# Layer 1 edge stage of a two-layer graph network: where the inverse root, the normalisation and the edge vectors are made

**Profiler page.** One profiled execution on the slowest core, in us unless ns is written; L12 is line 12 of the kernel. 1 busy time (PEld: TensorE's weight loads), 2 busy tenths in 40 slices (PEclk: granted clock), 3 DMA queues, 4 the chain that ended last, 5 costly groups with the idle time before them and its releaser, 6 DMA issues. The chain is left out here.

```text
span 2937.5 us, 68880 instructions
## 1 busy us (share of the span) xinstructions
PE 2408.2 (82%) x14998; PEld 2023.7 (69%) x14998; DVE 2288.2 (78%) x9604; ACT 1778.5 (61%) x4904; POOL 2382.6 (81%) x2287
## 2 busy tenths in 40 slices
PE   2320888888887588888888759999999999999997
PEld 1110677777776467777777648888888888888886
DVE  7980455555544599999999749999999999999998
ACT  1210444444444244444444439999999999999998
POOL 6776678788876588888888659999999999999997
PEclk9999999999999799999999979999999999999999
DMA  5880688888877355555555476666666666666664
GB/s 205 354 333 6 149 203 201 194 203 200 202 187 177 69 86 85 82 86 83 85 85 83 59 133 231 226 226 226 225 226 226 226 226 226 226 227 223 227 227 166
DMA packets 401149, 521.96 MB, mean 178 GB/s; under 512 B 174666, under 2 KB 256848, under 8 KB 401104
## 3 DMA queue, kind: packets, MB, share of 16 engines
q1 hardware_dynamic: 317936, 453.21, 46.6%
q0 software_dynamic: 81536, 67.80, 17.3%
q10 hardware_dynamic: 1632, 0.46, 0.1%
HBM read 263.43 MB, written 257.40 MB: 177 GB/s over the span
## 5 line engine op out<-in xcount | busy, mean ns | idle before, releaser
L1364 PE MATMUL pair<-n1w,n_x1T 128*128 128x192 f32 (+2 forms) x2352 | 406.2, 322 | 0.0
L1425 ACT ACTIVATE n_x<-n_y,n_shift,n_rstd 128x160 f32<-128x160 f32 x784 | 344.1, 509 | 96.9 <-POOL n_shift L1313 96.8
L930 POOL DMA_INDIRECT d_agg<-g_total,g_rows x196 | 315.9, 1612 | 88.4 <-issue 68.6
L584 POOL DMA_INDIRECT d_agg<-total,rows x196 | 313.5, 1599 | 89.7 <-issue 53.1
L1364 PE MATMUL pair<-n0w,n_xT 128*128 128x160 f32 (+3 forms) x2352 | 365.7, 305 | 2.6 <-DVE n_y L1475 1.8
L1364 PEld LDWEIGHTS pair<-n1w,n_x1T 128*128 128x128 f32 x2352 | 348.8, 191 | 21.4
L1364 PEld LDWEIGHTS pair<-n0w,n_xT 128*128 128x128 f32 x2352 | 338.9, 191 | 13.7 <-ACT n_xT L1416 3.5
L1311 POOL TENSOR_TENSOR n_rstd<-n_var,n_half 128x8 f32<-128x8 f32 (+1 forms) x199 | 323.9, 1627 | 27.6 <-DVE n_var L1466 25.1
L1434 ACT ACTIVATE n_res<-n_z,n_shift,n_rstd 128x160 f32<-128x160 f32 x784 | 344.1, 512 | 2.8 <-POOL n_shift L1313 2.8
L1326 POOL TENSOR_TENSOR n_b<-n_b,n_x 128x640 f32<-128x640 f32 x196 | 302.5, 1544 | 15.4
L1387 PE MATMUL pair<-n_s,ident 128*128 128x384 f32 x784 | 285.4, 486 | 0.0
(11 more groups left out here) (199 smaller groups left out, 6510.9 us busy)
## 6 DMA issues: line engine op xcount, KB each, us to landing
d_agg<-zero SPq DMA_DIRECT2D x196, 384.0 KB
n_s<-d_agg SPq DMA_DIRECT2D x196, 384.0 KB, 4.1
d_agg<-zero SPq DMA_DIRECT2D x98, 644.0 KB, 3.5
n_s<-d_agg SPq DMA_DIRECT2D x196, 322.0 KB, 3.6
n_x<-in_x SPq DMA_DIRECT2D x196, 320.0 KB, 3.0
out<-n_res SPq DMA_DIRECT2D x196, 320.0 KB, 2.2
d_ybase<-yb SPq DMA_DIRECT2D x98, 160.0 KB
g_yb<-d_ybase SPq DMA_DIRECT2D x98, 160.0 KB, 2.2
```

The lines of the kernel that those rows point to most:

```text
L584: pool.indirect_dma_start(t["agg0"], at, total[:, q.h, j, :], None, compute_op=ALU.add).then_inc(s[f"sc{q.h}"], 16)
L930: pool.indirect_dma_start(t["agg1"], at, total[:, q.h, j, :], None, compute_op=ALU.add).then_inc(s[f"sc{q.h}"], 16)
L1364: return pe.matmul(o[:, d, c0:c0 + width], xTs[:, chunk * P:chunk * P + P], w[:, at:at + width], start=start, stop=stop, skip_group_check= ...
L1425: ins = act.activation(x1[:, q.h3, j, :], y[:, q.h, j, :], ACT.Identity, bias=shift[:, q.h, J + j:J + j + 1], scale=rstd[:, q.h, J + j:J + ...
```

**Starting point.**

| what | value |
|---|---|
| time, median of 3 | 2957.05 us (2953.22 to 2960.68) |
| the profiled execution's own time | 2939.31 us |
| its span in the trace | 2937.5 us |
| busy shares | PE 82%, DVE 78%, POOL 81%, ACT 61% |
| busy in 400 us within `edges1` (1250 to 1650 us) | PE 343.69, DVE 368.56, ACT 191.87, POOL 326.86 us |
| DMA share, granted clock in these 400 us | 0.51, 1.00 |

**Computes.**

```python
def _layernorm(x, axis=-1, eps=1e-05):
    m = jnp.mean(x, axis=axis, keepdims=True)
    v = jnp.var(x, axis=axis, keepdims=True)
    return (x - m) / jnp.sqrt(v + eps)
...
            h_s = s @ lin1_ws * a * _inv(S_IN)
            h_v = jnp.einsum('nci,cd->ndi', v, lin1_wv) * a[:, :, None] * _inv(V_IN)
            hid = jax.nn.silu(edge_scalars @ fc_w1 * _inv(R))
            w = hid @ fc_w2 * _inv(FC_HID)
            w1, w2, w3, w4, w5 = jnp.split(w, [64, 128, 160, 192], axis=-1)
            es = h_s[edge_src]
            ev = h_v[edge_src]
            e0 = edge_attr[:, :1]
            e1 = edge_attr[:, 1:4]
            m_s1 = w1 * es * e0
            m_s2 = w4 * jnp.einsum('eci,ei->ec', ev, e1) * _inv(3)
            m_v1 = (w2 * es)[:, :, None] * e1[:, None, :]
            m_v2 = w3[:, :, None] * ev * e0[:, :, None]
            m_v3 = w5[:, :, None] * jnp.cross(ev, e1[:, None, :]) * _inv(2)
...
    x = _layernorm(x + _L0_gnn_ref(x, ...), axis=-1)
    x = _layernorm(x + _L1_gnn_ref(x, ...), axis=-1)
```

**Change tried.** POOL's power is gone. DVE now takes the inverse root of three pairs (six columns) at once, by a seed from the bits of the float and three steps of Newton's iteration, each step an instruction of 128x6 that waits for the one before. The product of root and source attribute (`ra`) and the shift (`off`) come from the same part. ACT makes x1 from y by four activations with scale and bias, a pass ahead of the pass in which PE turns it; DVE's four normalising instructions go. y has six buffers in place of two, and gathers, loads and `layer0` run two pairs further ahead. The rearranged edge attributes `ye` come straight from transfers, in three transfers a pair where there were two, and DVE's three copies go. PE's order changes: `turn` comes before `network1` and `out`.

```diff
-        keep("a_src", [P, TILES])
+        keep("a_src", [P, TILES + 2])
...
-        half = sb("g_half", [P, 4])
-        e4 = sb("g_e4", [P, 2, 2, 4])
+        neg = sb("g_neg", [P, 6])
+        seed = sb("g_seed", [P, 6], I32)
+        sq = sb("g_sq", [P, 6])
+        t1 = sb("g_t1", [P, 6])
+        r1 = sb("g_r1", [P, 6])
+        r2 = sb("g_r2", [P, 6])
         e64 = sb("g_e64", [P, 2, 2, 64])
-        ye = sb("g_ye", [P, 2, 2, 6])
+        ye = sb("g_ye", [P, 6, 2, 6])
         al = sb("g_al", [P, 2])
-        y = sb("g_y", [P, 2, 2, FEAT])
+        y = sb("g_y", [P, 6, 2, FEAT])
         stats = sb("g_stats", [P, 2, 6])
-        mv = sb("g_mv", [P, 2, 2, 2])
-        var = sb("g_var", [P, 2, 2])
-        rstd = sb("g_rstd", [P, 2, 2])
-        ra = sb("g_ra", [P, 2])
+        mv = sb("g_mv", [P, 6, 2])
+        var = sb("g_var", [P, 6])
+        rstd = sb("g_rstd", [P, 6])
+        ra = sb("g_ra", [P, 2, 3, 2])
+        off = sb("g_off", [P, 2, 3, 2])
...
                 def load_edges(q):
                     if not first(q, 2):
-                        sp.wait_ge(s["ye"], q.g - 1)
                         sp.wait_ge(s["eTp"], q.g - 1)
                     if last(q):
                         sp.wait_ge(s["pad"], 1)
-                    for name, to in (("edge_attr_4", e4), ("edge_attr_64", e64)):
+                    for name, to, c0, n in (("edge_attr_4", ye[:, q.h6, :, 0:4], 0, 4), ("edge_attr_4", ye[:, q.h6, :, 4:6], 1, 2),
+                                            ("edge_attr_64", e64[:, q.h, :, :], 0, 64)):
                         if last(q):
                             e = 2 * (PAIRS - 1) * P
-                            sp.dma_start(to[:, q.h, 0, :], t[name][e:e + P, :]).then_inc(s[f"ein{q.h}"], 16)
-                            sp.dma_start(to[0:TAIL, q.h, 1, :], t[name][e + P:EDGES, :]).then_inc(s[f"ein{q.h}"], 16)
+                            sp.dma_start(to[:, 0, :], t[name][e:e + P, c0:c0 + n]).then_inc(s[f"ein{q.h}"], 16)
+                            sp.dma_start(to[0:TAIL, 1, :], t[name][e + P:EDGES, c0:c0 + n]).then_inc(s[f"ein{q.h}"], 16)
                         else:
-                            v = t[name][bass.ds(q.g * (2 * P), 2 * P), :].rearrange("(j p) c -> p j c", j=2)
-                            sp.dma_start(to[:, q.h, :, :], v).then_inc(s[f"ein{q.h}"], 16)
-
-                passes(sp, PAIRS, [(5, load), (3, load_edges)])
+                            v = t[name][bass.ds(q.g * (2 * P), 2 * P), c0:c0 + n].rearrange("(j p) c -> p j c", j=2)
+                            sp.dma_start(to, v).then_inc(s[f"ein{q.h}"], 16)
+
+                passes(sp, PAIRS, [(7, load), (3, load_edges)], 5)
...
-                        pool.wait_ge(s["ye"], q.g - 1)
-                        pool.memset(e4[:, q.h, 1, :], 0.0).then_inc(s["pad"], 1)
-
-                def root(q):
-
-                    if q.h == 1:
-                        pool.wait_ge(s["var"], q.g + 1)
-                        if not first(q, 2):
-                            pool.wait_ge(s["ra"], q.g - 1)
-                        pool.tensor_tensor(rstd[:, :, :], var[:, :, :], half[:, :].rearrange("p (g j) -> p g j", g=2),
-                                           ALU.pow).then_inc(s["rstd"], 1)
+                        pool.wait_ge(s["msg"], q.g - 5)
+                        pool.memset(ye[:, q.h6, 1, :], 0.0).then_inc(s["pad"], 1)
...
-                passes(pool, PAIRS, [(2, pad), (-1, scatter), (5, gather(0)), (5, gather(1)), (4, root)])
+                passes(pool, PAIRS, [(2, pad), (-1, scatter), (7, gather(0)), (7, gather(1))])
...
-                    pe.wait_ge(s[f"ein{q.h}"], (q.u + 1) * 32 + 32 * last(q))
+                    pe.wait_ge(s[f"ein{q.h}"], (q.u + 1) * 48 + 48 * last(q))
...
-                passes(pe, PAIRS, [(1, linear), (2, turn_edges), (-1, add_up), (0, turn_mid), (2, network1),
-                                   (0, out), (2, turn), (2, network2)])
+                passes(pe, PAIRS, [(1, linear), (2, turn_edges), (-1, add_up), (0, turn_mid), (2, turn), (2, network1),
+                                   (0, out), (2, network2)])
...
+                def norm(q):
+
+                    act.wait_ge(s["off"], q.u3 + 1)
+                    if not first(q, 2):
+                        act.wait_ge(s["xTp"], q.g - 1)
+                    for j in range(2):
+                        for of, c0, n in ((0, S * j, S), (S, 2 * S + VC * j, VC)):
+                            ins = act.activation(x1[:, q.h, c0:c0 + n], y[:, q.h6, j, of:of + n], ACT.Identity,
+                                                 bias=off[:, q.h6 // 3, q.h3, j:j + 1],
+                                                 scale=ra[:, q.h6 // 3, q.h3, j:j + 1])
+                    ins.then_inc(s["x1"], 1)
...
-                passes(act, PAIRS, [(6, sources), (1, targets), (1, weights), (2, edges_turned), (-1, summed), (0, mid_turned), (2, network),
-                                    (0, scalars_out), (2, turned), (0, equal)], 5)
+                passes(act, PAIRS, [(8, sources), (1, targets), (1, weights), (2, edges_turned), (-1, summed), (0, mid_turned), (2, turned),
+                                    (2, network), (3, norm), (0, scalars_out), (0, equal)], 5)
...
+                dve.memset(k["a_src"][:, TILES:TILES + 2], 0.0)
+                dve.tensor_tensor(a2[:, :], k["a_src"][:, 0:TILES], k["a_src"][:, 0:TILES], ALU.mult).then_inc(s["a2"], 1)
...
+                    if not first(q, 6):
+                        dve.wait_ge(s["x1"], q.g - 5)
...
-                        ins = dve.bn_aggr(mv[:, q.h, j, :], stats[:, j, :])
+                        ins = dve.bn_aggr(mv[:, 2 * q.h3 + j, :], stats[:, j, :])
                     ins.then_inc(s["mv"], 1)
-                    dve.wait_ge(s["mv"], q.g + 1)
-                    if not first(q, 2):
-                        dve.wait_ge(s["rstd"], q.u)
-                    dve.tensor_scalar(var[:, q.h, :], mv[:, q.h, :, 1], EPS, None, ALU.add).then_inc(s["var"], 1)
-
-                def norm(q):
-
-                    dve.wait_ge(s["rstd"], q.u + 1)
-                    dve.tensor_tensor(ra[:, :], rstd[:, q.h, :], k["a_src"][:, bass.ds(q.g * 2, 2)], ALU.mult).then_inc(s["ra"], 1)
-                    dve.wait_ge(s["ra"], q.g + 1)
-                    if not first(q, 2):
-                        dve.wait_ge(s["xTp"], q.g - 1)
-                    for j in range(2):
-                        for of, c0, n in ((0, S * j, S), (S, 2 * S + VC * j, VC)):
-                            ins = dve.tensor_scalar(x1[:, q.h, c0:c0 + n], y[:, q.h, j, of:of + n], mv[:, q.h, j, 0:1],
-                                                    ra[:, j:j + 1], ALU.subtract, ALU.mult)
-                    ins.then_inc(s["x1"], 1)
-
-                def attributes(q):
-                    dve.wait_ge(s[f"ein{q.h}"], (q.u + 1) * 32 + 32 * last(q))
-                    dve.tensor_copy(ye[:, q.h, :, 0:3], e4[:, q.h, :, 1:4])
-                    dve.tensor_copy(ye[:, q.h, :, 3:5], e4[:, q.h, :, 1:3])
-                    dve.tensor_copy(ye[:, q.h, :, 5:6], e4[:, q.h, :, 0:1]).then_inc(s["ye"], 1)
+
+                def root(q):
+
+                    if q.h3 == 2 or last(q):
+                        n, at = 11, q.h6 // 3
+                        v = var[:, :]
+                        dve.wait_ge(s["mv"], q.g + 1)
+                        dve.tensor_scalar(v, mv[:, :, 1], EPS, None, ALU.add).then_inc(s["var"], 1)
+                        dve.wait_ge(s["var"], q.u3 + 1)
+                        dve.tensor_scalar(seed[:, :], v.bitcast(I32), -0.5, float(0x5F3759DF), ALU.mult, ALU.add)
+                        dve.tensor_scalar(neg[:, :], v, -0.5, None, ALU.mult).then_inc(s["step"], 1)
+                        dve.wait_ge(s["step"], q.u3 * n + 1)
+                        for i, (old, new) in enumerate(((seed[:, :].bitcast(F32), r1[:, :]), (r1[:, :], r2[:, :]), (r2[:, :], rstd[:, :]))):
+                            dve.tensor_tensor(sq[:, :], old, old, ALU.mult).then_inc(s["step"], 1)
+                            dve.wait_ge(s["step"], q.u3 * n + 3 * i + 2)
+                            dve.tensor_tensor(t1[:, :], sq[:, :], neg[:, :], ALU.mult).then_inc(s["step"], 1)
+                            dve.wait_ge(s["step"], q.u3 * n + 3 * i + 3)
+                            dve.scalar_tensor_tensor(new, t1[:, :], 1.5, old, ALU.add, ALU.mult).then_inc(s["step"], 1)
+                            dve.wait_ge(s["step"], q.u3 * n + 3 * i + 4)
+                        if not (isinstance(q.g, int) and q.g < 6):
+                            dve.wait_ge(s["x1"], q.u3 * 3 - 3)
+                        to = ra[:, at, :, :].rearrange("p g j -> p (g j)")
+                        dve.tensor_tensor(to, rstd[:, :], k["a_src"][:, bass.ds(q.u3 * 6, 6)], ALU.mult).then_inc(s["step"], 1)
+                        dve.wait_ge(s["step"], q.u3 * n + 11)
+                        dve.scalar_tensor_tensor(off[:, at, :, :].rearrange("p g j -> p (g j)"),
```

(44 more changed lines are left out.)

**Estimate beforehand.** POOL and DVE were taken as having no room; passes of 7.0 us were to average 6.7 us, close above POOL's 6.5 us floor, gaining 37 us less some 3 us for filling: 2923 us, range 2898 to 2946.

**Outcome.** The edit cost 2.9% of the run time.

The changed kernel takes 3039.15 us (median of 4, 3035.11 to 3046.38) against 2958.86 us for the kernel before in the same measurement: 1.0288 times as long, with an interval of 1.0253 to 1.0322. It is slower by 80 us where a gain of 34 us was forecast.

What follows compares the result with a forecast made beforehand.

Steps and rivals of the forecast that it cites:

- Passes of 8.1, 6.0 and 6.0 us: Layer 1 edge stage: DVE needs about 8.1 us in a pass with the root, PE about 6.0 in others; mean 6.7 us.
- POOL's floor, 6.5 us a pass once its power is gone: POOL in the layer 1 edge stage: without the root, 0.55 us a pass, scatter and gather leave about 6.5 us.
- Only a pass of slack lies between the sums and POOL's scatters: Layer 1 edge stage: the root comes in one lump, with one pass of slack before POOL's scatters; mean pass 6.7 us.
- The root in one lump, 2.6 us every third pass: DVE: some 14 dependent small instructions, 154 ns and a little handover each, about 2.6 us every third pass, 0.9 us on average.
- ACT can take the normalising: ACT: four instructions, each under 479 ns, mostly fit its idle time of 1.7 us a pass before the following copy.
- The way to slower: DVE: root steps near 0.35 us, a 5 us lump PE can't absorb, mean pass 7.2 us, time 2977 us; slower 0.10.

**Why the prediction was wrong.**

The main cause is the gather's place. The change made POOL's queue part of a dependency loop that binds: a gather stands behind a scatter, the scatter waits for the sums, the sums for the message, the message for DVE, and DVE for the rows of an earlier gather. With the gathers (and the index copies that feed them) moved one pair further ahead into a third buffer, and nothing else altered, the changed kernel took 2934.4 us, 0.9949 times the kernel before in place of 1.0288: some 100 us less, more than the whole loss of 80 us. That kernel still had the root in one lump, the normalising on ACT, the third edge transfer and PE's new order, so none of these makes the loss by itself. The same edit made to the kernel before changed nothing (0.9992 times, 0.9962 to 1.0021). The root's lump has its share: it lies on the same loop, and spreading it also undid most of the loss, though it left the kernel no faster than the one before (1.0076 times, 1.0047 to 1.0105).

Point by point:

- *Passes of 8.1, 6.0 and 6.0 us.* This is the step that failed. The prediction built each pass from the work of one engine, DVE's for the pass with the root and PE's for the other two, checked the mean against POOL's sum, and had no term for an engine that waits for rows on their way. The changed kernel's passes are about 9.5 to 11.3 us with the root, 10.4 us in the mean, and 5.8 to 7.7 us without, 6.7 us in the mean. In 51 passes DVE idled 39.1 us in front of the gathered rows (0.0 before) and POOL 105.5 us in front of its scatters (38.1 us before, in 57 passes), while no engine was full: of 400 us PE was busy for 316.87, DVE 290.69, POOL 265.90 and ACT 239.33. With the gathers early the passes are 9.06, 5.76 and 5.76 us in the timeline and 6.87 us in the mean, against a forecast mean of 6.7 us: so the sum comes near once its condition holds, and the time then is 0.9949 times that of the kernel before (0.9912 to 0.9986), a gain of some 15 us where 34 us was forecast.
- *POOL's floor, 6.5 us a pass once its power is gone.* The issues and gaps did come to that, but they are the time of a pass only if POOL can always go on to its next instruction, and it could not: hardly more than the gap that every issue has lay in front of its scatters before, 1.0 us on average after.
- *"Only a pass of slack lies between the sums and POOL's scatters."* There was no such slack to average with, because the gather behind the scatter was itself due. In the kernel before DVE reached the rows 1.92 to 2.61 us after the gather's instruction and always found them there; in the changed kernel its waits ended 1.79 to 2.06 us after. So less than 1 us of room was left in that place, and DVE's four normalising instructions, 1.04 us, had been lying in the time in which the rows land. By the timelines, taking them off DVE's queue moved DVE up to the wait and no further; a kernel with the normalising alone put back was not run. With a constant in place of Newton's steps DVE idled 54.1 us in 56 passes in front of the rows, and the pass was 7.06 us though POOL and DVE had both lost work. That this equals the 7.07 us of the kernel before is chance: there POOL was occupied throughout, with 38.1 us in front of 114 scatters, here it idled 67.3 us in front of as many.
- *The root in one lump, 2.6 us every third pass.* The amount was near: 2.94 us in the trace, in steps of 0.2 us. The prediction let the two passes around the lump shrink to 6.0 us and pay for it. They couldn't, since the loop held them at 6.7 us in the mean, and the lump lay on the same loop, so it was added in full. By the ratios to the kernel before, spreading the same 14 instructions over three passes gave back some 63 us, and a constant in place of Newton's steps some 78 us.
- *ACT can take the normalising.* This held: four instructions of 452 ns, and its idle time in front of the message copy went from 97.7 to 4.7 us in 400 us. The third edge transfer, of which the prediction didn't speak, cost little as well: DVE waited 4.0 us for edge attributes in 400 us.
- *The way to slower* was named as root steps of 0.35 us. The steps were 0.2 us; the loss came by another way.
- *PE's clock* was not foreseen. In each pass with the root PE stands still for 3.4 to 4.1 us, and behind some of these waits, three of the six between 1344 and 1464 us, the granted clock is at 0.50 (1.2 GHz) for some 5 us of work. Yet with PE kept busy through that wait by matmuls that nobody reads the clock was 1.00 in the 400 us looked at and the kernel still took 3031.8 us, 1.0257 times the kernel before (1.0218 to 1.0295). PE at half speed mostly filled time in which it would have waited.

What a page could have warned of: the Trainium skill's page "Perfetto Trace Analysis", section "DMA Instruction — SWDGE (GPSIMD)", says that the profile ends such an instruction where its descriptors have been generated, not where the data have moved. By that rule, the trace agrees: DVE's waits for the rows ended 1.79 to 2.06 us after the gather's instruction did. The Trainium skill's page "DMA: Bandwidth & Descriptors", section "Anatomy of one DMA — SWDGE (gpsimd) path", gives such a transfer a fixed part of about 2.0 us for setup and completion. The 1.79 to 2.06 us of this trace lie beside it, though they are counted from the end of the instruction.

Open: with gathers early and the root spread, the kernel took 2923.4 us, 0.9898 times the kernel before (0.9864 to 0.9933), and the pass is 6.68 us where POOL's issues alone would make about 6.5. POOL idled 75.8 us in front of 119 scatters there, 12.3 us of it put down to the landing of the scatter before; what holds the rest was not tried. How the 80 us divide between the lump and the late rows has no single answer, as each costs more in the presence of the other: taking away either one undoes most of the loss.

**What to carry to other kernels.**

Before work is taken off an engine, look at what that engine would reach sooner, and when that arrives: an instruction with no idle time before it may be covering a transfer's landing with the very work that is to go. Where one queue holds both the end of one pass (a scatter) and the start of a later one (a gather), follow the loop once around through the other engines, landings included, divide it by the passes it spans, and compare that with the engines' sums; in this kernel a lump of work on such a loop was not averaged out: it was added to its pass in full. When the loop binds, one more buffer and one pair more of lead for the early part can be worth more than all the work saved: here some 100 us, where the work saved was to bring 34 us.

**What the runs showed of the hardware that was not expected.**

PE waited 3.4 to 4.1 us for the message in the passes with the root. Behind three of six such waits looked at the granted clock was 0.50 for some 5 us of work, and behind the others it stayed at 1.00, in a stage in which PE was busy for 79% of the time. Keeping PE busy with matmuls that nobody reads held it at 1.00 and saved some 9 us of 3039, less than the intervals tell apart.

A chain of dependent 128x6 instructions on DVE went at 0.20 us a step, 0.17 us of it in the instruction; an instruction of 128x2 takes 0.15 us in the kernel before, so that four columns more cost hardly any time.

DVE went on with the rows of an indirect gather 1.79 to 2.06 us after the end of POOL's gather instruction in the profile, in the 34 of 51 passes in which it had to wait for them.
